# Moving the norm and the B, C and delta projections of a later chunk into the last quarter of a chunk

**Profiler page.** One profiled execution on the slowest core, in us unless ns is written; L12 is line 12 of the kernel. 1 busy time (PEld: TensorE's weight loads), 2 busy tenths in 40 slices (PEclk: granted clock), 3 DMA queues, 4 the chain that ended last, 5 costly groups with the idle time before them and its releaser, 6 DMA issues. The chain is left out here.

```text
span 686.1 us, 8892 instructions
## 1 busy us (share of the span) xinstructions
PE 476.6 (69%) x1985; PEld 235.8 (34%) x1985; DVE 559.2 (82%) x950; ACT 376.2 (55%) x660; POOL 506.5 (74%) x289
## 2 busy tenths in 40 slices
PE   0886747795596679468747957585888523987874
PEld 0343211331132124113312411242343412987763
DVE  3369999699969969996998899999999692665553
ACT  1578934962667477358736754963562101655552
POOL 5504899589859976995997699799756444677774
PEclk9998967898889779898987988988899655999998
DMA  7083534503611460353146035714702398877760
GB/s 181 6 163 93 116 69 99 98 15 90 134 25 43 99 122 0 86 117 61 31 99 134 0 69 155 164 41 98 245 1 122 112 261 280 300 289 290 259 227 17
DMA packets 47308, 82.53 MB, mean 120 GB/s; under 512 B 9453, under 2 KB 18993, under 8 KB 47024
## 3 DMA queue, kind: packets, MB, share of 16 engines
q1 hardware_dynamic: 42752, 76.51, 41.9%
q0 software_dynamic: 2496, 4.76, 2.8%
q10 hardware_dynamic: 2032, 0.95, 0.6%
HBM read 31.46 MB, written 9.45 MB: 60 GB/s over the span
## 5 line engine op out<-in xcount | busy, mean ns | idle before, releaser
L414 POOL TENSOR_TENSOR h<-h,bc_rep 128x2048 f32<-128x2048 f32 x63 | 285.1, 4525 | 12.2 <-POOL carry L406 12.2
L504 DVE TENSOR_TENSOR_SCAN h<-da,carry,dbu 128x512 f32<-128x512 f32 x228 | 279.6, 1271 | 4.8 <-PE y_ps L844 3.4
L844 PE MATMUL y_ps<-h,gather 128*32 128x512 f32 x496 | 134.7, 693 | 50.0 <-POOL h L414 50.0
L489 DVE TENSOR_TENSOR dbu<-w_ps,bc_rep 128x512 f32<-128x512 f32 x228 | 146.2, 691 | 27.1 <-PE w_ps L826 27.1
L681 ACT ACTIVATE da<-delta_rep,a_rep 128x512 f32<-128x512 f32 x228 | 148.7, 711 | 4.0 <-DVE h L504 3.3
L826 PE MATMUL w_ps<-w,spread 128*128 (+1 forms) x114 | 63.5, 640 | 39.6 <-DVE h L504 23.7
L787 PE MATMUL pa<-xn_t,w_tap 128*128 (+1 forms) x128 | 73.3, 728 | 18.9 <-ACT ln_relu L633 18.0
L844 PEld LDWEIGHTS y_ps<-h,gather 128*32 128x32 f32 x496 | 29.7, 125 | 153.0 <-issue 88.2
L406 POOL COPY carry<-h 128x4 f32 (+1 forms) x63 | 11.9, 190 | 76.3 <-DVE h L504 76.3
L1204 POOL DMA_INDIRECT rows<-x_rows,id_in x39 | 38.2, 979 | 22.7 <-DMA x_rows<-x_ext 11.1
L1215 POOL DMA_INDIRECT out<-done_rows,id_out x39 | 39.7, 1018 | 17.8 <-DVE done_rows L1363 9.0
(11 more groups left out here) (198 smaller groups left out, 691.6 us busy)
## 6 DMA issues: line engine op xcount, KB each, us to landing
now<-record SPq DMA_DIRECT2D x39, 579.0 KB, 3.8
bc_rep<-bc_scratch SPq DMA_DIRECT2D x32, 512.0 KB, 10.3
delta_rep<-delta SPq DMA_DIRECT2D x256, 64.0 KB, 2.0
record<-w_turned SPq DMA_DIRECT2D x2, 2048.0 KB, 11.4
x_rows<-x_ext SPq DMA_DIRECT2D x4, 532.0 KB, 9.7
x_ext<-in_L_attn_x SPq DMA_DIRECT2D x4, 512.0 KB, 9.0
xn_t<-in_L_ffn_W SPq DMA_DIRECT2D x1, 2048.0 KB, 9.6
w_turned<-xn_t SPq DMA_DIRECT2D x1, 2048.0 KB, 14.2
```

Of the source, the lines that this page charges most:

```text
L414: g.tensor_tensor(hk, hk, c_rep, ALU.mult).then_inc(hc_done, J)
L489: v.tensor_tensor(dbu[k % 2][:, :], w_ps[gr % 2][:, :], bc_rep[:, at(f % 2, 1), j, :].rearrange("p o t -> p (o t)"), ALU.mult).then_inc(mu ...
L504: v.tensor_tensor_scan(h[:, k % H_RING, :], da_bank[k][:, :] if on_pool(f, k) else da[:, k % DA_RING, :], dbu_pool[:, k, :] if on_pool(f, ...
L844: last = t.matmul(y_ps[half][DG * q:DG * q + DG, :], gather[:, :], h[:, k % H_RING, :], start=False, stop=(j == J - 1))
```

**Old kernel.**

| | before |
|---|---|
| time, median of 3 | 687.68 us |
| profiled execution: its own time / its span | 687.83 us / 686.1 us |
| busy: VectorE / GpSimd / TensorE / ScalarE | 559.2 / 506.5 / 476.6 / 376.2 us |
| chunk 0, 50.1 to 107.4 us | 57.4 us |
| chunk 3, 232.2 to 293.7 us | 61.5 us; VectorE busy 55.65, GpSimd 51.24, granted TensorE clock 0.86 |
| window 416 to 472 us (chunk 6) | 56.0 us, VectorE busy 56.0 |
| a pair of multiplies and a pair of scans on VectorE | 3.54 us from start to start |
| copy of B and C / exp of one tile on ScalarE | 0.57 / 0.69 us |

**Computes.**

```
xn = layer_norm(x);  u, z = split(xn @ in_proj_w)
u = silu(conv(u));   dt, B, C = split(u @ x_proj_w)
delta = softplus(dt @ dt_proj_w + dt_proj_b)
h_t = exp(delta * A) * h_(t-1) + delta * B_t * u_t     # per channel and state
y_t = sum_n(h_t * C_t) + u * D
out = residual + (y * silu(z)) @ out_proj_w
```

**Modification.** Before, the norm of chunk f+2 and the projections of B, C and delta of chunk f+1 stand in the first quarter of chunk f. Now the norm of chunk f+3 and the projections of chunk f+2 stand in its last quarter; only chunk 0 has both. On ScalarE the log of softplus moves from k=18 to k=20, the block of silus likewise, and the output x1 from k=28 to k=24. On TensorE the spreads of groups 2 and 3 stand ahead of the projections of u, and spread 5 ahead of that of z.

```diff
-            body(0, first=True, second=True, finish=False)
-            with eng.Fori(1, CHUNKS - 2) as f:
-                body(f, first=True, second=True, finish=True)
-            body(CHUNKS - 2, first=False, second=True, finish=True)
-            body(CHUNKS - 1, first=False, second=False, finish=True)
+            body(0, third=True, first=True, second=True, finish=False)
+            with eng.Fori(1, CHUNKS - 3) as f:
+                body(f, third=True, first=True, second=True, finish=True)
+            body(CHUNKS - 3, third=False, first=True, second=True, finish=True)
+            body(CHUNKS - 2, third=False, first=False, second=True, finish=True)
+            body(CHUNKS - 1, third=False, first=False, second=False, finish=True)
...
                 for k in range(K):                       # ScalarE
                     exp_tile(f, k)
-                    if first and k == 5:
+                    if not finish and k == 4:
+                        bc_out(f + 1)
+                    if not finish and k == 5:
                         normalise(f + 2)
-                    if second and k == 4:
-                        bc_out(f + 1)
-                    if first and k == 8:
+                    if not finish and k == 8:
                         norm_out(f + 2)
-                    if second and k == 11:
+                    if second and k == (5 if finish else 11):
                         softplus_parts(f + 1)
-                    if second and k == 13:
+                    if second and k == (9 if finish else 13):
                         softplus_exps(f + 1)
-                    if second and k == 18:
+                    if second and k == 20:
                         softplus_logs(f + 1)
-                    if k == 26:
+                    if finish and k == 24:
+                        x1_out(f - 1)
+                    if third and k == 25:
+                        normalise(f + 3)
+                    if k == 27:
                         base_out(f)
-                    if finish and k == 28:
-                        x1_out(f - 1)
-                    if first and k == 18:
+                    if third and k == 29:
+                        norm_out(f + 3)
+                    if first and k == 30:
+                        bc_out(f + 2)
+                    if first and k == 20:
                         to_silu()
...
-                    if second and k == 18:
+                    if second and k == 20:
                         to_exp()
...
                 for gr in range(G):                      # TensorE
-                    if gr + 1 < G and not (finish and second and gr == 1):
+                    if not finish:
+                        if gr + 1 < G:
+                            spread_w(f, gr + 1)
+                        if gr == 0:
+                            project_bc_dt(f + 1)
+                            transpose_x(f + 2)
+                            project_delta(f + 1, True)
+                    elif gr == 0:
+                        spread_w(f, 1)
+                        spread_w(f, 2)
+                        sum_states(f - 1, 3)
+                    elif gr == 1:
+                        spread_w(f, 3)
+                    elif 3 <= gr < 7 and gr != 4:
                         spread_w(f, gr + 1)
-                    if second and gr == 0:
-                        project_bc_dt(f + 1)
-                        if finish:
-                            spread_w(f, 2)
-                            sum_states(f - 1, 3)
-                        if first:
-                            transpose_x(f + 2)
-                        project_delta(f + 1, first)
-                    if finish and not second and gr == 1:
-                        sum_states(f - 1, 3)
                     if first and gr in (1, 2):
                         project_u(f + 2, gr - 1)
                     if gr >= 3 and gr % 2:
                         sum_states(f, (gr - 3) // 2)
+                    if finish and gr == 3:
+                        spread_w(f, 5)
                     if first and gr == 3:
                         project_z(f + 2)
+                    if third and gr == 6:
+                        transpose_x(f + 3)
+                    if first and gr == 7:
+                        project_bc_dt(f + 2)
+                        project_delta(f + 2, third)
```

More of the change, by code:

```diff
@@ L295, in _, with body @@
             delta_replicate(0)
-            def body(f, first, second, finish):
+            def body(f, third, first, second, finish):
                 if second and not first:
@@ L725, in turned_out, with body @@
                 a.activation(stage[:, n % E, :], pa[0][:, :], ACT.Identity).then_inc(wev_done, 1)
-            def body(f, first, second, finish):
+            def body(f, third, first, second, finish):
                 for k in range(K):
                     exp_tile(f, k)
-                    if first and k == 5:
+                    if not finish and k == 4:
+                        bc_out(f + 1)
+                    if not finish and k == 5:
                         normalise(f + 2)
-                    if second and k == 4:
-                        bc_out(f + 1)
-                    if first and k == 8:
+                    if not finish and k == 8:
                         norm_out(f + 2)
-                    if second and k == 11:
+                    if second and k == (5 if finish else 11):
                         softplus_parts(f + 1)
-                    if second and k == 13:
+                    if second and k == (9 if finish else 13):
                         softplus_exps(f + 1)
-                    if second and k == 18:
+                    if second and k == 20:
                         softplus_logs(f + 1)
-                    if k == 26:
-                        base_out(f)
-                    if finish and k == 28:
-                        x1_out(f - 1)
-                    if first and k == 18:
+                    if finish and k == 24:
[3 more added lines that the diff above has]
+                    if k == 27:
+                        base_out(f)
+                    if third and k == 29:
[3 more added lines that the diff above has]
+                    if first and k == 20:
                         to_silu()
@@ L918, in turn, with body @@
                 last.then_inc(wtr_done, 1)
-            def body(f, first, second, finish):
+            def body(f, third, first, second, finish):
                 for gr in range(G):
-                    if gr + 1 < G and not (finish and second and gr == 1):
-                        spread_w(f, gr + 1)
-                    if second and gr == 0:
-                        project_bc_dt(f + 1)
-                        if finish:
-                            spread_w(f, 2)
-                            sum_states(f - 1, 3)
-                        if first:
-                            transpose_x(f + 2)
-                        project_delta(f + 1, first)
-                    if finish and not second and gr == 1:
-                        sum_states(f - 1, 3)
+                    if not finish:
[12 more added lines that the diff above has]
+                    elif 3 <= gr < 7 and gr != 4:
+                        spread_w(f, gr + 1)
                     if first and gr in (1, 2):
```

**Predicted.** The prediction took VectorE as the bound where the change acts. A 29 us gain in chunks 1 to 5 less 26 us of new wait in chunks 0 to 5 left 3 us: 684.5 us, range 677 to 692.

**After the run.** Slower: a run takes 2.0% more time than it did.

The kernel after takes 701.65 us (median of 4 runs, 700.62 to 702.71), the one before 687.6 us on the same chip (686.86 to 689.11). The ratio is 1.0202, with a 95% interval of 1.0177 to 1.0226: 14 us slower.

The account below looks back on a forecast made before the run.

Parts of the forecast that it names:

- a gain of 29 us in chunks 1 to 5: VectorE, chunks 1 to 5: the multiply's wait at k=12 and a 0.5 us scan wait go, 5 x 5.9 = 29 us.
- a new wait of 26 us in chunks 0 to 5: VectorE before the scan of k=31: about 4.3 us of new wait a chunk, in six chunks, 26 us.
- the wait for spread 3: VectorE's multiply of k=12, chunks 1 to 5: all 27.1 us goes, as spread 3 precedes the projection of u.
- the copy of B and C ahead of the exp of k=31: ScalarE at k=30: needs the projection behind the third sum, delaying the exp; about 4.3 us a chunk, chunks 0 to 5.
- from the log's table load to the end of GpSimd's sixth multiply: Chain ahead of the third sum: 29.8 us in the trace, less 2.4 of GpSimd's wait, so 27.5.
- the third sum of states: TensorE, ahead of the projection: waits for GpSimd's sixth multiply, then takes 5.2 us.
- its way to the slower side: TensorE at half clock through third sum and projection: about 9 us, not 7.1; wait 6.3 us in six chunks; kernel 696 us.
- the output x1 at k=24: Rival in the follow-up runs: ScalarE's output copy x1 at k=24 costs the last chunk's time; no chance given.

**Why the prediction was wrong.**

The prediction was 684.5 us, 3 us faster, with a range of 677 to 692. The kernel took 701.65 us against 687.6 on the same chip.

- **The main cause has no term in the prediction: the last chunk (chunk 7) takes 72.9 us instead of 60.2.** Seven chunks together moved by 0.3 us (421.95 to 422.21), and the part behind the chunks is as long as before. The prediction added up a gain of 29 us in chunks 1 to 5 and a new wait of 26 us in chunks 0 to 5, and put the last chunk at nothing without a reason. That is the step that failed. The diff's new TensorE branch also holds for the last chunk, and the log at k=20 for chunk 6, and neither was followed to its end. The other seven chunks came out 0.3 us slower, not 3 us faster.
- **Part of it is the order on TensorE in the last chunk.** The fourth sum of states of chunk 6 now stands ahead of the first scoring steps and waits for GpSimd's last multiply; ScalarE stands 13.1 us at the copy of a scoring step with the exp of k=5 behind it, and a scan waits 9.6 us. With only this sum put ahead in the kernel before, the time rose from 684.97 to 691.51 us (ratio 1.0084). With TensorE's old order put back in the last chunk of the kernel after, the ratio to before fell from 1.0202 to 1.0139, 4.3 us.
- **The larger part is TensorE's clock, set off by 1.4 us of lateness.** The log of softplus at k=20 instead of k=18 makes GpSimd end chunk 6 1.4 us later. Even with its old order in the last chunk, TensorE then idles 1.3 us ahead of the fourth sum, does it in 6.5 us instead of 5.4, and runs much of the scoring (the small steps that rate finished tokens against the experts' centroids) at a granted clock of 0.50 of full speed where the kernel before had 1.00. With the old order in the last chunk and the log of chunk 6 back at k=18, the ratio fell from 1.0139 to 1.0026, 7.7 us; with the log left late and one useless matmul in TensorE's gap it fell to 1.0027, though these two ran on another chip than the kernel with the old order alone. Both put 1.1% back, and in both the clock was 1.00 again for at least 7 us behind the sum. The two parts, 4.3 and 7.7 us, make 12.0 of the 14; the last 2 us no run places. A gap alone does not do it: with the sum put ahead in the kernel before, TensorE idled 8.4 us, started the sum 7.4 us after the start of the chunk, and had the clock at 1.00 behind it; in all four kernels whose clock fell again soon after its rise, the unbroken work with the sum began only 8.7 us after the start of the chunk or later.
- **That the wait for spread 3 goes: right.** It was 27.1 us in five waits, and with it went 0.5 us a chunk of waiting for a sum; none is left in chunks 1 to 5 after the change, 29.8 us removed against 29 forecast. But the spread's new place does not earn this alone. With spread 3 moved early and the projections left in the first quarter, the kernel took 680.1 us against 684.97, chunks 1 to 5 gained 10.8 us and not 29, and 13.8 us of new waits for sums stood in them: the gap had covered for a late TensorE. The kernel after has none of these waits in chunks 1 to 5; that the projections' move kept them away is likely, but no run moved the projections alone.
- **That the copy of B and C ahead of the exp of k=31 adds a wait in chunks 0 to 5: right in its chain, short in size.** Forecast were 4.3 us a chunk and 26 us, measured 4.3 to 5.7 and 31.6. In chunk 3 it was 27.4 us from the log's table load to the end of GpSimd's sixth multiply, against 27.5 forecast. The term that was mis-sized is the third sum of states, taken at 5.2 us from the trace before; it took 6.2 us, after 9.2 us of idling, at a clock of 0.50 in its first part. The prediction had this as its way to the slower side, and priced it at 6.3 us a chunk in six chunks; measured were 5.3 on average. That its 696 us lie nearer to 701.65 than its forecast is luck: the missing time is in the last chunk.
- **That the output x1 at k=24 costs the last chunk's time: not so.** With x1 at k=24 the last chunk took 59.6 us once TensorE's order and the log of chunk 6 were back.

Not settled: why the last chunk also took 67.5 us when only spread 3 was moved in the kernel before. TensorE idled 1.1 us ahead of the sum there too, began it 8.7 us after the start of the chunk, and the clock was 0.50 in most of the scoring, so the same mechanism fits, but no run filled that gap. Nor do the runs show why the clock stays up after one rise and falls soon after another.

**What to carry to other kernels.**

When a change reorders the body of a loop, walk through the peeled first and last iterations as well: a branch that is harmless in the middle may stand ahead of other work there, here small steps that two engines hand back and forth. Where TensorE is about to start such steps at its lower clock, a delay of 1.3 us can cost far more than its length (here 7.7 us), and a longer gap that ends sooner can cost no clock at all (8.4 us here); look at the granted clock by stretches, and test with a useless matmul in the gap. And before a removed wait is counted as gain, ask which engine used the pause to catch up.

**What the runs showed of the hardware.**

- One gap of 1.3 us on TensorE went with 7.7 us of device time: from 18 to 30 us after the start of the last chunk the granted clock was 0.50 instead of 1.00, and a transpose with its copy and small matmul, a chain in which each engine waits for the other, took 2.0 us a step instead of 1.36. The same scoring step's two transposes took 0.67 us at 0.50 and 0.42 at 1.00.
- A gap of 8.4 us ahead of the same sum, which began 7.4 us after the start of the chunk and not 8.9, did not lower the clock behind it: 1.00 for the 10 us after the sum.
- A matmul of 1.91 us whose result nobody reads made the kernel 1.1% faster, by its ratio to the kernel before (1.0027 instead of 1.0139).
- The sum of 16 matmuls took 3.63 us at a clock of 1.00, and 4.61, 5.17, 5.40, 6.22 and 6.46 us where the clock was 0.50 at its start and rose on the way.
